# A decoder layer's attention: the next batch's first row step moved ahead of the batch boundary, and the context value products regrouped

### Which function is being tuned?

```
scores = einsum('bqe,bke->bqk', x @ W_qk, x) * SCALE + (kpos - qpos) * slope   # causal
out    = softmax(scores) @ (x @ W_v.T);   x = layernorm(x + out)
v = (ctx @ Wv.T).reshape(N, 154, 16, 32);  k = (ctx @ Wk.T).reshape(N, 154, 16, 32)
```

### What does the change do?

Two parts. The first row step of a batch (`scores 0`, `exps 0`, `xT 3`, `xT 4`, `v 1`, `v 2`) leaves the head of the loop's plan: for the first batch it goes to the end of the plan "first", for the others to the end of the batch before, `scores` and `exps` between that batch's last two value products, the rest behind its last. TensorE waits ahead of the next batch until `v 0` to `v 2` have left their banks. In the context part the host pads the last 26 rows of each batch to 32 and puts them behind the 4 x 128 others; the four 26-row value products become one of 128 rows, and a key product takes 512 or 128 columns in place of 308.

```diff
-        for i in range(NT):
+        for i in range(1, NT):
...
-            if i == 0:
-                steps += [step("exps", 0), *splits, *value(1, 2)]
-            elif i == NT - 1:
+            if i == NT - 1:
...
-            between = [[step("q", 0, h, ahead=True) for h in range(2)], [], [step("v", 0, ahead=True)], []]
+            between = [[step("q", 0, h, ahead=True) for h in range(2)], [],
+                       [step("v", 0, ahead=True), step("scores", 0, 0, ahead=True), step("exps", 0, ahead=True)],
+                       [step(what, at, ahead=True) for what, at in (("xT", LEAD), ("v", 1), ("xT", LEAD + 1), ("v", 2))]]
...
-    PLANS = {"first": [step("xT", j) for j in range(LEAD)] + [step("q", 0, 0), step("q", 0, 1), step("v", 0)],
+    PLANS = {"first": [step("xT", j) for j in range(LEAD)] + [step("q", 0, 0), step("q", 0, 1), step("v", 0),
+                       step("scores", 0, 0), step("exps", 0), step("xT", LEAD), step("xT", LEAD + 1), step("v", 1), step("v", 2)],
...
-        NB = B * CTX
+        NB = B * P + B * Q
...
             for c in range(C):
-                for pair in range(2):
+                for part, at, n in ((0, 0, B * P), (1, B * P, B * Q)):
...
-                        mm = pe.matmul(bank[2 * c + pair][:, 0:2 * CTX], ctx_wk[:, e, c * P:(c + 1) * P],
-                                       ctx_sb[:, e, pair * 2 * CTX:(pair + 1) * 2 * CTX],
-                                       start=(e == 0), stop=(e == C - 1))
+                        mm = pe.matmul(bank[2 * c + part][:, 0:n], ctx_wk[:, e, c * P:(c + 1) * P],
+                                       ctx_sb[:, e, at:at + n], start=(e == 0), stop=(e == C - 1))
...
-            for b in range(B):
-                for part, at, n in ((0, b * CTX, P), (1, b * CTX + P, CREM)):
-                    pe.wait_ge(c_k_kept, b + 4 * part + 1)
-                    for e in range(C):
-                        mm = pe.matmul(bank[b + 4 * part][0:n, :], ctx_sb[:, e, at:at + n], ctx_wv[:, e, :],
-                                       start=(e == 0), stop=(e == C - 1))
+            for free, at in ((B, B * P), *((b, b * P) for b in range(B))):
+                pe.wait_ge(c_k_kept, free + 1)
+                for e in range(C):
+                    mm = pe.matmul(bank[free][:], ctx_sb[:, e, at:at + P], ctx_wv[:, e, :],
+                                   start=(e == 0), stop=(e == C - 1))
...
-                            if i > 0:
+                            if i > 2:
                                 out_of_bank(pe, "mm", kind, n, ("v", False, i))
...
                 if kind != "last":
-                    for h in range(2):
-                        out_of_bank(pe, "mm", kind, n, ("q", kind == "loop", 0, h))
-                    out_of_bank(pe, "mm", kind, n, ("v", kind == "loop", 0))
+                    for i in range(3):
+                        out_of_bank(pe, "mm", kind, n, ("v", kind == "loop", i))
...
-                        act.wait_ge(s_full, b * ROWS + FROM_ONE)
+                        if kind != "first":
+                            act.wait_ge(s_full, b * ROWS + FROM_ONE)
...
+            dve.wait_ge(c_v_full, 1)
             for b in range(B):
-                dve.wait_ge(c_v_full, b + 1)
-
-                dve.tensor_copy(ctx_vm[:, b, :], bank[b][:])
-                src = bank[4 + b][0:CREM, :].rearrange("p (c r d) -> p c r d", c=C, r=4)
+                src = bank[B][Q * b:Q * b + CREM, :].rearrange("p (c r d) -> p c r d", c=C, r=4)
                 for r in range(4):
-                    last = dve.tensor_copy(ctx_vr[32 * r:32 * r + CREM, b, :, r * DH:(r + 1) * DH], src[:, :, r, :])
-                last.then_inc(c_v_kept, 1)
+                    dve.tensor_copy(ctx_vr[Q * r:Q * r + CREM, b, :, r * DH:(r + 1) * DH], src[:, :, r, :])
+            for b in range(B):
+                dve.wait_ge(c_v_full, b + 2)
+                dve.tensor_copy(ctx_vm[:, b, :], bank[b][:]).then_inc(c_v_kept, 1)
```

More of the change, by code:

```diff
@@ L465, in _ @@
             for c in range(C):
-                for pair in range(2):
-                    if (c, pair) == (1, 1):
+                for part, at, n in ((0, 0, B * P), (1, B * P, B * Q)):
+                    if (c, part) == (1, 1):
                         pe.wait_ge(fold_kept, C + 1)
                     for e in range(C):
-                        mm = pe.matmul(bank[2 * c + pair][:, 0:2 * CTX], ctx_wk[:, e, c * P:(c + 1) * P],
-                                       ctx_sb[:, e, pair * 2 * CTX:(pair + 1) * 2 * CTX],
-                                       start=(e == 0), stop=(e == C - 1))
+                        mm = pe.matmul(bank[2 * c + part][:, 0:n], ctx_wk[:, e, c * P:(c + 1) * P],
+                                       ctx_sb[:, e, at:at + n], start=(e == 0), stop=(e == C - 1))
                     mm.then_inc(c_k_full, 1)
             pe.wait_ge(c_wv_loaded, 16)
-            for b in range(B):
-                for part, at, n in ((0, b * CTX, P), (1, b * CTX + P, CREM)):
-                    pe.wait_ge(c_k_kept, b + 4 * part + 1)
-                    for e in range(C):
-                        mm = pe.matmul(bank[b + 4 * part][0:n, :], ctx_sb[:, e, at:at + n], ctx_wv[:, e, :],
-                                       start=(e == 0), stop=(e == C - 1))
+            for free, at in ((B, B * P), *((b, b * P) for b in range(B))):
[3 more added lines that the diff above has]
+                                   start=(e == 0), stop=(e == C - 1))
                 mm.then_inc(c_v_full, 1)
@@ L503, in body @@
                     elif what == "scores":
-                        if k == 0 and i > 0 and i % 2 == 0:
+                        if k == 0 and i % 2 == 0:
                             for h in range(2):
-                                out_of_bank(pe, "mm", kind, n, ("q", False, i // 2, h))
+                                out_of_bank(pe, "mm", kind, n, ("q", ahead, i // 2, h))
                         earlier = CUM[i - 1] + k + 1 if i > 0 and k < NCH[i - 1] else 0
@@ L553, in _ @@
             for c in range(C):
[L554 to L558, removed]
+                for part, keys, n in ((0, slice(0, P), P), (1, slice(P, CTX), Q)):
+                    act.wait_ge(c_k_full, 2 * c + part + 1)
+                    out = ctx_kT[:, :, c, keys]
+                    turned = bank[2 * c + part][:, 0:B * n].rearrange("p (b n) -> p b n", b=B)
+                    act.activation(out, turned[:, :, 0:CREM] if part else turned, ACT.Copy).then_inc(c_k_kept, 1)
             for w, pair in enumerate((wqk, wv)):
@@ L1562 @@
         "xT_tiles": x.reshape(B * NT, P, C, P).transpose(0, 3, 2, 1).reshape(B * NT, P, D),
-        "ctxT": g["ctx_1024"].reshape(B * CTX, D).T,
+        "ctxT": np.concatenate([g["ctx_1024"][:, :P].reshape(B * P, D),
+                                np.pad(g["ctx_1024"][:, P:], ((0, 0), (0, Q - CREM), (0, 0))).reshape(B * Q, D)]).T,
         "mask": g["mask_Bx1x1xS2_ik0"].reshape(B, CTX),
```

### What did one profiled run look like?

One profiled execution on the slowest core, in us unless ns is written; L12 is line 12 of the kernel. 1 busy time (PEld: TensorE's weight loads), 2 busy tenths in 40 slices (PEclk: granted clock), 3 DMA queues, 4 the chain that ended last, 5 costly groups with the idle time before them and its releaser, 6 DMA issues.

```text
span 2634.0 us, 47285 instructions
## 1 busy us (share of the span) xinstructions
PE 2499.5 (95%) x14760; PEld 2010.4 (76%) x14760; DVE 1372.1 (52%) x4751; ACT 1195.7 (45%) x3491; POOL 806.3 (31%) x1288
## 2 busy tenths in 40 slices
PE   8999999999999999999768999999999999999997
PEld 4788878888788887888546777777777777777775
DVE  1443435443454335443345666655666655666654
ACT  1222223222222222221277766667666667666652
POOL 2121111221122112211213444444444444444444
PEclk9999999999999999999879999999999999999999
DMA  4331123211231113211612323122323123223101
GB/s 147 111 94 53 49 64 105 72 49 56 79 104 59 44 53 109 76 50 47 167 39 63 75 64 74 43 65 70 73 64 74 39 68 70 66 71 74 38 26 39
DMA packets 129242, 183.32 MB, mean 70 GB/s; under 512 B 11490, under 2 KB 80227, under 8 KB 129124
## 3 DMA queue, kind: packets, MB, share of 16 engines
q1 hardware_dynamic: 102308, 93.80, 14.5%
q0 software_dynamic: 26816, 87.94, 10.3%
HBM read 110.56 MB, written 71.14 MB: 69 GB/s over the span
## 4 chain that ended last, share of the span: by engine, by line
PE 40%; ACT 5%; DVE 3%; issue 2%; POOL 1%; DMA 0%; ACTq 0%; DVEq 0%; POOLq 0%
PE p_mmp L56 9%; PE p_mmp L58 8%; PE p_mmp L57 8%; PE p_trp L1177 3%; ACT post_probs L1286 3%; PE p_mmp L1201 3%; PE p_mmp L1199 2%; PE p_scores L1164 2%; PE p_trp L1134 2%; DVE post_probs L1369 1%; PE p_trp L1188 1%; PE p_trp L1181 1%; ACT post_hT_hi L1253 1%; ACT post_qT L1302 1%; DVE post_hT_lo L1348 1%
## 5 line engine op out<-in xcount | busy, mean ns | idle before, releaser
L1286 ACT ACTIVATE post_probs<-post_probs,post_shift 128x154 f32<-128x154 f32 x1024 | 418.3, 412 | 120.2 <-DVE post_shift L1372 113.3
L591 ACT ACTIVATE attn_pT_hi<-a_trp 128x512 fp32r<-128x512 f32 (+3 forms) x160 | 85.0, 532 | 563.4 <-PE a_trp L520 563.4
L1369 DVE CUSTOM_DVE_ANT_0 post_probs<-p_scores,post_mask_row 128x154 f32<-128x154 f32 x1024 | 254.2, 316 | 71.7 <-PE p_scores L1164 66.2
L56 PE MATMUL scores<-attn_xT_hi,attn_qT_lo 128*128 128x512 f32 (+3 forms) x640 | 229.6, 359 | 9.4 <-issue 5.0
L58 PE MATMUL scores<-attn_xT_hi,attn_qT_hi 128*128 128x512 f32 (+3 forms) x640 | 229.6, 359 | 0.0
L57 PE MATMUL scores<-attn_xT_lo,attn_qT_hi 128*128 128x512 f32 (+3 forms) x640 | 229.2, 358 | 0.0
L56 PE MATMUL a_mmp<-attn_v_hi,attn_pT_lo 128*128 128x512 f32 x544 | 221.1, 407 | 1.8 <-DVE attn_pT_lo L665 1.8
L58 PE MATMUL a_mmp<-attn_v_hi,attn_pT_hi 128*128 128x512 f32 x544 | 213.1, 392 | 0.0
L57 PE MATMUL a_mmp<-attn_v_lo,attn_pT_hi 128*128 128x512 f32 x544 | 212.4, 390 | 0.0
L673 DVE CUSTOM_DVE_ANT_0 attn_probs<-scores,attn_alibi 128x512 f32<-128x512 f32 (+3 forms) x160 | 97.8, 611 | 191.9 <-PE scores L58 186.5
L1286 ACT ACTIVATION_READ_ACCUMULATOR post_probs<-post_probs,post_shift 128x1 f32 x1024 | 192.7, 188 | 0.0
(11 more groups left out here) (244 smaller groups left out, 6444.9 us busy)
## 6 DMA issues: line engine op xcount, KB each, us to landing
attn_x_in<-xT_tiles_in SPq DMA_DIRECT2D x64, 256.0 KB, 2.8
attn_res<-x_rows_in POOLq DMA_DIRECT2D x64, 256.0 KB, 3.0
x<-attn_res POOLq DMA_DIRECT2D x64, 256.0 KB, 2.3
x1T_hi<-attn_x1T_hi POOLq DMA_DIRECT2D x64, 256.0 KB, 2.8
x1T_lo<-attn_x1T_lo POOLq DMA_DIRECT2D x64, 256.0 KB, 3.1
post_x1T_hi<-x1T_hi SPq DMA_DIRECT2D x64, 256.0 KB, 5.0
post_x1T_lo<-x1T_lo SPq DMA_DIRECT2D x64, 256.0 KB, 7.3
post_x_res<-x SPq DMA_DIRECT2D x64, 256.0 KB, 2.7
```

The lines of the kernel that those rows point to most:

```text
L56: pe.matmul(out, ll, rh, start=start, stop=False, skip_group_check=skip)
L591: act.activation(pT[m % 2][0][:, 0:w], trp[bank_of("tr", kind, key)][:, 0:w], ACT.Copy) \
L1286: act.activation(head, head, ACT.Exp, bias=shift[:, at % 2, j:j + 1], scale=float(DH) ** -0.5, accum_out=row_sum[:, at % 2, j:j + 1]).then ...
L1369: dve.tensor_tensor_reduce(probs[n % 2][:, j, :], scores[:, j % 4, at:at + CTX], mask_row[:], 1.0, CUT, ALU.add, ALU.max, row_max[:, j:j + ...
```

### What were the times without the change?

| what | before |
|---|---|
| time, median of 3 (range) | 2635.81 us (2633.16 to 2636.9) |
| profiled execution: its own time / its span | 2635.54 us / 2634.0 us |
| TensorE (PE) matmuls busy | 2499.5 us, 95% of the span |
| VectorE (DVE) / ScalarE (ACT) busy | 1372.1 us (52%) / 1195.7 us (45%) |
| granted TensorE clock, mean | 0.985 of full speed |

### What happened to the run time?

Change in run time: -0.45%.

| what | before | after |
|---|---|---|
| time, median (range) | 2634.6 us, six runs (2633.16 to 2636.9) | 2623.31 us, six runs (2619.57 to 2623.74) |
| profiled execution: own time / span | 2635.54 / 2634.0 us | 2619.57 / 2618.1 us |
| span from the last row of the attention to the end | 1349.3 us | 1346.6 us |

The ratio is 0.9955, 95% interval 0.9945 to 0.9965: 11.3 us faster by the medians. The profiled execution of the changed kernel was the fastest of its six, so the two traces are 15.9 us apart. Of these, 2.7 us lie in the second part, which the change does not touch: it took 1346.2 to 1349.3 us in the six traces of this document, and no run here shows why.

A forecast was written before the change was run, and what follows sets the result against it. TensorE was taken to bound both changed places. About -8.8 us in the context part and +1 us at the boundaries gave -8 us, 2628 us; the forecast was 2627 us, range 2620 to 2632.

The forecast's parts named there:

- Three value products go: Context part: eight value products become five, each 3.6 us whether of 26 or 128 rows, so -10.8 us.
- The short key products are bound by their weight loads: Context part: 128-column key products take about 1.5 us for eight loads of 0.19 us, not 0.9; all key products +3.2 us.
- No copies behind the last value copy: End of the context part: four small copies (1.16 us) come first and no longer follow the last value copy, -1.2 us.
- The clock: Side remark without a place or chance of its own: a clock that stays up would give 2620 us.
- the sum had 8.8: Context part: value products -10.8, key products +3.2 and copies -1.2 us, together about -8.8 us.
- The boundary, +0.3 us each time: Between batches, three times: TensorE's idle time goes from 4.7 to 5.0 us, about +0.3 us each, +1 in all.
- the forecast 4.0: Ahead of the jump: TensorE waits 1.76 us for the last value tile's eviction, then the jump's 2.25 us follow in full.
- The last boundary: Third batch boundary: counted like the other two, with a jump back, at about +0.3 us.
- The slow case, about 2640 us: Boundary waits grow, jump wholly exposed, clock held down: some 4 us a boundary; short key products 3 us each; slower: 0.04.

### Why was the prediction right, and where it was not?

The forecast was 2627 us (2620 to 2632), faster, with the gain in the context products and nothing net from the batch boundary. Measured were 2623.31 us. Direction and split were right, several terms were not, and a part of the agreement is luck: at the start the forecast saw 5.1 us too little gain, and at the boundaries it missed losses and a gain that cancelled. **The main cause is the context part:** with it alone the kernel took 2621.74 us against 2636.69 (ratio 0.9947, 0.9932 to 0.9962), and with the boundary part alone 2635.18 (0.9993, 0.9984 to 1.0002).

- *Three value products go, -10.8 us.* Right: 28.7 us became 17.3. A product of 26 rows took 3.62 us and one of 128 rows 3.60, for both stream the same 512 columns.
- *The short key products are bound by their weight loads, +3.2 us.* Wrong: 16.7 became 17.4 us, +0.7. The step took the 0.19 us of a load's row for the interval between loads. Behind each other nine loads took 1.08 us, 0.11 us apart, so loads overlap and a product of 128 columns takes about 0.9 us, its share of the 3.6 us that 512 columns take. The Trainium skill, in "TensorE: Matmul & The Clock Gate", section "Step-by-step: what each phase is for", says that the queue pulls weight loads ahead of running matmuls; the trace agrees, with 0.11 us between loads whose rows last 0.19.
- *No copies behind the last value copy, -1.2 us.* Right: the idle time ahead of the queries fell from 3.66 to 2.59 us.
- *The clock.* The forecast had it only as a remark ("a clock that stays up would give 2620 us"), not as a term. Before, it fell twice around the first batch's first row step: to 0.51 of full speed among the first queries (71.5 to 75.0 us), behind 3.66 us of idle time, and to a mean of 0.75 from 83.5 to 87.0 us, behind the 1.76 us wait for the first value tile. After the change it was 1.00 in both places. The first fall costs 0.8 us. That the shorter idle time removed it is not shown: with four copies put back behind the last value copy the idle time was 3.82 us and the clock fell again, but with the three waits at the end of a batch taken out of the changed kernel it fell too, behind 2.59 us. Over all traces it fell in three of three with 3.66 to 3.82 us and in one of three with 2.59. The second comes to 1.6 us (from the first query product to the first row's end it took 26.0 us with the context part alone and 24.4 with the whole change) and was there in both traces with the old row step and in none of the four with the moved one. The wait itself only moved, as forecast: 1.77 us ahead of the scores at 78.09 us, behind which the clock stayed at 1.00. Why the same wait lowers it in one place and not in the other, no run here shows. At the end of the first row the changed kernel was 13.9 us ahead where the sum had 8.8: of the difference 2.5 us are the key products and 2.4 the clock.
- *The boundary, +0.3 us each time.* Near in the sum of all three (+1 forecast, 0.9 us gained), wrong in each, so the sum is luck. At the two jumps back the kernel lost 1.6 and 1.8 us, because the forecast took the 2.25 us of idle time at the jump for its whole length. TensorE's first matmul behind a jump came 3.6 and 4.1 us after the end of the last eviction that it waited for (379.97 to 383.57 us at the first jump) before the change, and 3.8 and 4.4 us after (376.98 to 380.74 us). Where there is no jump, at the last boundary, it came 0.3 us after (988.28 to 988.59 us). Before, that eviction was done while the last value products still ran, and they hid a part of the jump; after, the wait is for the last tile's eviction, behind which nothing is left to run. So 5.1 and 5.8 us lie open and not the forecast 4.0. With those three waits taken out the kernel took 2613.22 us, 0.9908 of the time before (0.9892 to 0.9923), and TensorE no longer stood idle at the jumps; behind the first it waited 1.92 and 1.97 us for other engines instead, and in place of the losses of 1.6 and 1.8 us it gained 0.4 and 1.3 there. So it is shown that the moved value products hide the jump if no wait stands between, and that this wait is what the boundary part gave back. The clock was low behind the first jump both before (0.53) and after (0.50), so it does not tell the two apart; what it costs there is not shown.
- *The last boundary* has no jump, so the forecast's cost did not apply. It gained 4.3 us. Before, TensorE waited there 1.66, 1.46 and 3.24 us, the last for a query eviction that stood behind input tiles which ScalarE still awaited, and the clock then went to a mean of 0.72 for 6 us; after, the tiles are asked for 27.5 us and not 31.7 us behind the fifteenth row step (at 985.11 us) and the waits are 1.05, 1.67 and 0.81 us. A part of it is not the moved step's: with the context part alone, so with the old boundary, 2.7 us came there too, as that last wait was 2.01 us and no fall followed. So what the moved step gives at this boundary is 1.5 to 4.4 us.
- *The slow case, about 2640 us.* By its own terms (4 us a boundary, short key products of 3 us) it adds up to about 2645. Neither came: the short key products took about 0.9 us each, and a jump cost the changed kernel at most 1.8 us more than before.

TensorE's waits in the attention summed to 32.8 us before, 33.0 with the boundary part alone and 32.4 with both parts: the moved row step changed their places, not their sum. The other five runs of the changed kernel took 2.6 to 4.2 us more than the profiled one. Their mean granted clock was 0.983 or 0.984 and not 0.985; by these rounded figures an estimate is 0.001 to 0.002 of 2620 us, 2.6 to 5.2 us, so a clock that fell oftener is the likely cause. Where it fell stays open, as those runs left no trace.

### What carries over to other kernels?

A product with few stationary rows can cost what a full one costs (3.62 us for 26 rows and 3.60 for 128), so gather the remainders of several batches into one; here that paid in full, as TensorE was what the start waited for. Moving work ahead of a loop's jump paid only when the engine did not then wait for that work's result before it jumped: leave the wait to the first consumer behind the jump. Take the interval between starts, not the duration of a row, as the price of an operation that overlaps itself.

### What did the runs show of the hardware?

A jump back cost TensorE 3.6 to 4.5 us from the end of the last awaited eviction to the next matmul, in each of the ten jumps of the five kernels that wait ahead of it (the kernel before, the changed one, each of its two parts alone, and the changed one with four copies put back behind the last value copy); without a jump it was 0.3 us. With the waits taken out and 5.5 us of queued matmuls ahead of the first jump (368.18 to 373.71 us), nothing of it showed. In the stretch from 376.98 to 380.74 us the instruction queues moved data, as this view of the DMA queues of the changed kernel has it (packets, MB, share of 16 engines):

```profile
q8 instruction: 1, 0.02, 1.6%
q14 instruction: 1, 0.01, 0.7%
```

At the boundary without a jump (988.0 to 991.0 us) they moved nothing. The Trainium skill, in "Runtime: NRT & Kernel Launch", section "Instruction fetch mechanics", says that a taken branch to a target outside the loaded window makes the engine fetch it first; that fits these packets, but the view does not say for which engine they were, and no run here changed the length of the loop, so it is argued and not shown.

Behind a wait of 1.75 us for the end of a batch's fifth row step the clock fell in some batches and not in others, with the same instructions: in the changed kernel not in the first two batches, but in the third (view by windows of 446 to 452 and 750 to 756 us: stretch, length, busy us and instructions of PE, PEld, DVE, ACT, POOL, then the granted clock, DMA share, GB/s):

```profile
446.00:452.00 6.00, 5.93 (x26) 4.94 (x27) 2.19 (x5) 0.60 (x1) 1.01 (x3) 1.00 0.00 1
750.00:756.00 6.00, 5.13 (x15) 4.06 (x16) 1.63 (x3) 0.48 (x1) 0.75 (x2) 0.72 0.00 1
```

Each such fall cost 1.6 us against the kernel before, row step by row step. There were none in the first three batches of the kernel before, one in those of the whole change, two with either part alone and with the waits ahead of the jump taken out, and three with the four copies put back. Differences of 1.6 us between two traces can therefore be chance, and two kernels that differ by less need many runs.
